# Attention with values from zero-padded rows and row sums from columns of ones; expert rows turned two entries ahead

### What is the reference?

```python
q, k, v = map(to_win, jnp.split(x @ w_qkv, 3, axis=-1))
dots = jnp.einsum('bhwid,bhwjd->bhwij', q, k) * scale + bias        # + window masks
attn = jax.nn.softmax(dots, axis=-1)
out = jnp.einsum('bhwij,bhwjd->bhwid', attn, v)                      # then @ w_out + b_out
...
# experts: two of 16 (first block) or of 8 (second block) per token
h1 = x @ w1[e]; h2 = x @ w2[e]
y = (jax.nn.silu(h1) * h2) @ w3[e]                                    # weighted by the gate
```

### Which lines change?

In attention the transposed rows go into one tile `x_apart` in which each window's rows lie beside zeros; ScalarE writes both copies in one instruction. The values of the two heads of a pair are made by two matmuls of 256 columns from those rows, so that each lands on its own partitions with zeros elsewhere, and ScalarE moves the whole bank instead of VectorE moving quarters. The tile of values has two more columns per pair of heads that hold ones, so the output matmul gives the row sums as well. That matmul is done for each window of a pair by itself, onto the window's own 64 partitions, and VectorE takes the reciprocals from PSUM and normalises 128 partitions at once. In both expert stages the rows of an entry are turned two entries ahead of use instead of one, with two banks and four pairs of high and low tiles, and rows are loaded four entries ahead instead of three.

```diff
-        xt = [sb(f"xt{i}", [P, P]) for i in range(2)]
-        xt_twice = [sb(f"xt_twice{i}", [P, 2, 2, WIN]) for i in range(2)]
+        x_apart = [sb(f"x_apart{i}", [P, 2, 5 * WIN]) for i in range(2)]
-        v_blk = [[sb(f"v_blk{i}{u}", [P, 2, 4, C]) for u in range(2)] for i in range(2)]
+        v_blk = [[sb(f"v_blk{i}{u}", [P, 2, 4, C + 2]) for u in range(2)] for i in range(2)]
...
+                for tile in v_blk[0] + v_blk[1]:
+                    for e in range(2):
+                        nc.gpsimd.memset(tile[e * WIN:(e + 1) * WIN, :, :, C + e:C + e + 1], 1.0)
...
                 u = part - 3
-                pe.wait_ge(xt_spread.sem, xt_spread.count(n))
-                pe.wait_ge(v_kept.sem, v_kept.count(n - 1 + u, 4 - 2 * u))
-                nc.tensor.matmul(v_ps[:], xt_twice[i][:, u].rearrange("p a t -> p (a t)"),
-                                 wv_blk[:], start=True, stop=True).then_inc(v_done.sem, 1)
+                pe.wait_ge(xt_kept.sem, xt_kept.count(n))
+                pe.wait_ge(v_kept.sem, v_kept.count(n - 1 + u, 2 - u))
+                for e in range(2):
+                    own = slice(e * HEAD_DIM, (e + 1) * HEAD_DIM)
+                    last = nc.tensor.matmul(
+                        v_ps[:].rearrange("p (vg ed) -> p vg ed", ed=C)[:, :, own],
+                        x_apart[i][:].rearrange("p e x -> p (e x)")[:, e * 4 * WIN + u * P:e * 4 * WIN + (u + 1) * P],
+                        wv_blk[:].rearrange("p (vg ed) -> p vg ed", ed=C)[:, :, own], start=True, stop=True)
+                last.then_inc(v_done.sem, 1)
...
                 for g in range(4):
-                    last = nc.tensor.matmul(
-                        s_ps[u][:].rearrange("p (v g d) -> p v g d", v=2, g=4)[:, :, g],
-                        pt_sb[u][:, g * P:(g + 1) * P], v_blk[i][u][:, :, g], start=True, stop=True)
+                    for v in range(2):
+                        last = nc.tensor.matmul(
+                            s_ps[u][v * WIN:(v + 1) * WIN, g * (C + 2):(g + 1) * (C + 2)],
+                            pt_sb[u][:, g * P + v * WIN:g * P + (v + 1) * WIN], v_blk[i][u][:, v, g],
+                            start=True, stop=True)
...
         def act_keep_xt(act, n, i):
...
-            nc.scalar.activation(xt[i][:], xt_ps[:, 0:P], ACT.Copy).then_inc(xt_kept.sem, 1)
+            own = x_apart[i][:, :, 0:2 * P].rearrange("p e (u t) -> p e u t", t=P)[:, :, :, 0:WIN]
+            nc.scalar.activation(own, xt_ps[:, 0:P].rearrange("p (u t) -> p u t", u=2).unsqueeze(1)
+                                 .to_broadcast([P, 2, 2, WIN]), ACT.Copy).then_inc(xt_kept.sem, 1)
+
+        def act_keep_v(act, n, i, u):
+            act.wait_ge(v_done.sem, v_done.count(n, u + 1))
+            act.wait_ge(o_done.sem, o_done.count(n - 2))
+            nc.scalar.activation(v_blk[i][u][:].rearrange("p v g x -> p (v g) x")[:, :, 0:C],
+                                 v_ps[:].rearrange("p (vg ed) -> p vg ed", ed=C), ACT.Copy).then_inc(v_kept.sem, 1)
...
-            for a in range(2):
-                nc.vector.tensor_copy(xt_twice[i][:, :, a], src).then_inc(xt_spread.sem, 1)
...
-        def dve_keep_v(dve, n, i, u):
...
-        def dve_sum(dve, n, i, u):
...
-        def dve_normalise(dve, n, i, u):
+        def dve_normalise(dve, n, u):
...
+            o = s_ps[u][:, 0:4 * (C + 2)].rearrange("p (g x) -> p g x", g=4)
+            nc.vector.reciprocal(inv_sum[u][:].rearrange("p (g e) -> p g e", g=4), o[:, :, C:C + 2]
+                                 ).then_inc(sum_done.sem, 1)
+            dve.wait_ge(sum_done.sem, sum_done.count(n, u + 1))
+            nc.vector.tensor_tensor(
+                on_sb[u][:].rearrange("p (g e d) -> p g e d", g=4, e=2),
+                o[:, :, 0:C].rearrange("p g (e d) -> p g e d", e=2),
+                inv_sum[u][:].rearrange("p (g e) -> p g e", g=4).unsqueeze(3).to_broadcast([P, 4, 2, HEAD_DIM]),
+                ALU.mult).then_inc(on_done.sem, 1)
...
@@ act_step
                 act_keep_u(act, m, 1)
+                act_keep_v(act, m, i, 0)
             if has(m - 1):
                 act_keep_pt(act, m - 1, 0)
                 act_keep_pt(act, m - 1, 1)
             if at := unit(4):
                 route.front.act_hi(act, at[0], at[1])
+            if has(m):
+                act_keep_v(act, m, i, 1)
             if has(m - 1):
                 act_keep_ot(act, m - 1)
...
@@ experts_phase
-        x_hi, x_lo = ([sb(f"x_{x}{i}", [P, ROWS], F32R) for i in range(2)] for x in ("hi", "lo"))
+        x_hi, x_lo = ([sb(f"x_{x}{i}", [P, ROWS], F32R) for i in range(4)] for x in ("hi", "lo"))
-        xt_ps = ps("x_t_ps")
+        xt_ps = [ps("x_t_ps0"), ps("x_t_ps1")]
...
-            pe.wait_ge(lo_kept.sem, lo_kept.count(n - 1))
+            pe.wait_ge(lo_kept.sem, lo_kept.count(n - 2))
...
-            act.wait_ge(h2_done.sem, h2_done.count(n - 2))
-            nc.scalar.activation(x_hi[i % 2][:], xt_ps[:, 0:ROWS], ACT.Copy).then_inc(hi_kept.sem, 1)
+            act.wait_ge(h2_done.sem, h2_done.count(n - 4))
+            nc.scalar.activation(x_hi[i % 4][:], xt_ps[i % 2][:, 0:ROWS], ACT.Copy).then_inc(hi_kept.sem, 1)
...
         def sp_step(sp, q, i):
-            if at := at_step(q, i, 3):
+            if at := at_step(q, i, 4):
                 load_x(sp, *at)
             if at := at_step(q, i, 2):
                 load_w(sp, at[0], at[2])
...
-                if g == 0 and (at := at_step(q, i, 1)):
+                if g == 0 and (at := at_step(q, i, 2)):
                     pe_transpose(pe, *at)
```

More of the change, by code:

```diff
@@ L119, in attend @@
         prob = [[sb(f"prob{i}{u}", [P, HEADS * WIN]) for u in range(2)] for i in range(2)]
-        row_sum = [[sb(f"row_sum{i}{u}", [P, HEADS]) for u in range(2)] for i in range(2)]
-        inv_sum = [[sb(f"inv_sum{i}{u}", [P, HEADS]) for u in range(2)] for i in range(2)]
+        inv_sum = [sb(f"inv_sum{u}", [P, HEADS]) for u in range(2)]
         pt_sb = [sb(f"pt_sb{u}", [P, 512]) for u in range(2)]
@@ L131, in attend @@
         loaded = sig("loaded", 0)
+        cleared = sig("cleared", 0)
         a_made = sig("a_made", 0)
@@ L138, in attend @@
         xt_kept = sig("xt_kept")
-        xt_spread = sig("xt_spread", 4)
+        xt_spread = sig("xt_spread", 2)
         v_done = sig("v_done", 2)
-        v_kept = sig("v_kept", 4)
+        v_kept = sig("v_kept", 2)
         u_done = sig("u_done", 2)
@@ L148, in attend @@
         exp_done = sig("exp_done", 2)
-        sum_done = sig("sum_done", 4)
+        sum_done = sig("sum_done", 2)
         pt_done = sig("pt_done", 2)
@@ L152, in attend @@
         o_done = sig("o_done", 2)
-        on_done = sig("on_done", 4)
+        on_done = sig("on_done", 2)
         ot_done = sig("ot_done")
@@ L173, in _ @@
                     nc.gpsimd.memset(tile[:], value)
-                for tile in [a_blk] + xq_blk + v_blk[0] + v_blk[1]:
-                    nc.gpsimd.memset(tile[:], 0.0)
+                for tile in [a_blk] + xq_blk + x_apart + v_blk[0] + v_blk[1]:
+                    nc.gpsimd.memset(tile[:], 0.0).then_inc(cleared.sem, 1)
+                pool.wait_ge(cleared.sem, 9)
+                for tile in v_blk[0] + v_blk[1]:
+                    for e in range(2):
+                        nc.gpsimd.memset(tile[e * WIN:(e + 1) * WIN, :, :, C + e:C + e + 1], 1.0)
             @block.vector
@@ L269, in pe_front @@
                 for h in range(4):
-                    last = nc.tensor.matmul(u_ps[g][:, h * P:(h + 1) * P], a_blk[:, 4 * g + h], xt[i][:],
+                    last = nc.tensor.matmul(u_ps[g][:, h * P:(h + 1) * P].rearrange("p (u t) -> p u t", u=2),
+                                            a_blk[:, 4 * g + h], x_alone(i),
                                             start=True, stop=True)
@@ L275, in pe_front @@
                 pe.wait_ge(u_kept.sem, u_kept.count(n))
+                pe.wait_ge(xt_spread.sem, xt_spread.count(n))
                 pe.wait_ge(on_done.sem, on_done.count(n - 1))
@@ L315, in pe_back, with x_alone @@
                 last.then_inc(y_done.sem, 1)
+        def x_alone(i):
+            return x_apart[i][:, 0, 0:2 * P].rearrange("p (u t) -> p u t", t=P)[:, :, 0:WIN]
         def act_keep_xt(act, n, i):
@@ L319, in act_keep_xt @@
             act.wait_ge(u_done.sem, u_done.count(n - 2))
+            act.wait_ge(v_done.sem, v_done.count(n - 2))
             act.wait_ge(xt_spread.sem, xt_spread.count(n - 2))
-            nc.scalar.activation(xt[i][:], xt_ps[:, 0:P], ACT.Copy).then_inc(xt_kept.sem, 1)
+            own = x_apart[i][:, :, 0:2 * P].rearrange("p e (u t) -> p e u t", t=P)[:, :, :, 0:WIN]
[6 more added lines that the diff above has]
+                                 v_ps[:].rearrange("p (vg ed) -> p vg ed", ed=C), ACT.Copy).then_inc(v_kept.sem, 1)
         def act_keep_u(act, n, g):
@@ L331, in act_exp @@
             act.wait_ge(pt_done.sem, pt_done.count(n - 2))
-            act.wait_ge(sum_done.sem, sum_done.count(n - 2))
```

(45 more changed lines are left out.)

### Where does the old version spend its time?

How to read it: one execution, slowest core, us unless ns; L and a number is a source line. 1 busy time by engine, 2 the same in 40 slices (tenths; PEclk the granted TensorE clock), 3 DMA queues, 4 the chain that set the end, 5 groups by cost and what they waited for, 6 DMA issues and landing times. The chain is left out here.

```text
span 1649.7 us, 30072 instructions
## 1 busy us (share of the span) xinstructions
PE 1126.1 (68%) x7370; PEld 977.2 (59%) x7371; DVE 934.9 (57%) x3311; ACT 566.1 (34%) x1287; POOL 751.3 (46%) x993
## 2 busy tenths in 40 slices
PE   2877777877775166766650544445279999999992
PEld 2655555555553166666540443434179999999992
DVE  2888888888886222322223777777534444444443
ACT  1443433433432022222210655455233333333330
POOL 1325555555555445655550376666613333333331
PEclk9999999999997555555555555555589999999996
DMA  4000000000000333323215121211154444444434
GB/s 144 1 1 27 19 22 26 18 21 26 18 21 29 104 90 92 104 89 94 89 61 172 34 62 45 59 46 53 62 181 166 163 154 153 161 163 156 153 127 160
DMA packets 85148, 138.83 MB, mean 84 GB/s; under 512 B 22950, under 2 KB 58918, under 8 KB 84582
## 3 DMA queue, kind: packets, MB, share of 16 engines
q1 hardware_dynamic: 65432, 109.41, 20.2%
q0 software_dynamic: 17920, 27.04, 5.0%
q10 hardware_dynamic: 1728, 1.60, 0.3%
HBM read 41.58 MB, written 35.49 MB: 47 GB/s over the span
## 5 line engine op out<-in xcount | busy, mean ns | idle before, releaser
L1216 POOL DMA_INDIRECT m_done<-m_y_sb,m_x_in x304 | 291.9, 960 | 438.0 <-DVE m_y_sb L1287 366.0
L1281 DVE TENSOR_TENSOR m_ht<-m_h_ps,m_silu 114x512 f32<-114x512 f32 (+1 forms) x296 | 183.4, 620 | 394.0 <-PE m_h_ps L1241 164.5
L1241 PE MATMUL m_h_ps<-m_x_lo,m_w_now 128*114 128x256 f32 (+1 forms) x1024 | 308.6, 329 | 92.7 <-issue 50.6
L1019 POOL DMA_INDIRECT m_sent<-m_rows,m_slot x256 | 255.2, 997 | 103.9 <-issue 75.0
L1274 ACT ACTIVATE m_silu<-m_h_ps 114x512 f32<-114x512 f32 (+1 forms) x296 | 159.8, 540 | 411.8 <-PE m_h_ps L1241 344.7
L1254 PE MATMUL m_y_ps<-m_w_down,m_ht 114*128 (+1 forms) x2048 | 293.4, 288 | 0.2 <-issue 0.2
L1254 PEld LDWEIGHTS m_y_ps<-m_w_down,m_ht 114*128 114x128 f32 (+1 forms) x2048 | 288.0, 213 | 1.4 <-issue 0.5
L1241 PE MATMUL m_h_ps<-m_x_hi,m_w_now 128*114 128x256 f32 (+1 forms) x1024 | 280.7, 302 | 0.0
L1241 PEld LDWEIGHTS m_h_ps<-m_x_lo,m_w_now 128*114 128x114 f32 (+1 forms) x1024 | 203.8, 199 | 107.4 <-issue 63.3
L1241 PEld LDWEIGHTS m_h_ps<-m_x_hi,m_w_now 128*114 128x114 f32 (+1 forms) x1024 | 206.8, 202 | 0.0
L250 POOL TENSOR_TENSOR t_sb<-t_sb,row_max 128x512 f32<-128x512 f32 x64 | 66.8, 1044 | 194.2 <-DVE row_max L382 194.2
(11 more groups left out here) (197 smaller groups left out, 1935.9 us busy)
## 6 DMA issues: line engine op xcount, KB each, us to landing
m_w_now<-m_w_up_both SPq DMA_DIRECT2D x72, 684.0 KB
m_x_in<-m_sent SPq DMA_DIRECT2D x152, 130.0 KB
m_w_now<-m_w_up_both SPq DMA_DIRECT2D x80, 128.0 KB
m_back<-m_done SPq DMA_DIRECT2D x32, 256.0 KB, 6.1
m_w_up_raw<-in_m_w_up SPq DMA_DIRECT2D x16, 342.0 KB
m_done<-m_y_sb,m_x_in POOLq DMA_INDIRECT x304
m_sent<-m_rows,m_slot POOLq DMA_INDIRECT x256
m_sent<-m_fill_rows SPq DMA_DIRECT2D x1, 2080.0 KB, 6.4
```

The lines of the kernel that those rows point to most:

```text
L1019: nc.gpsimd.indirect_dma_start(out=moe.sent, out_offset=bass.IndirectOffsetOnAxis(ap=slot[i][:, k, t:t + 1], axis=0), in_=rows[i][:, t, k] ...
L1216: nc.gpsimd.indirect_dma_start(out=moe.done, out_offset=bass.IndirectOffsetOnAxis(ap=x_in[i][:, s, 2 * C:2 * C + 1].bitcast(U32), axis=0), ...
L1241: last = nc.tensor.matmul(bank[b][0:hidden, c * ROWS:(c + 1) * ROWS], w_now[i % KEPT][:, at:at + hidden], x[i % 2][:], start=x is x_lo, st ...
L1281: nc.vector.tensor_tensor(ht[k][:], h2_ps[b][0:hidden, 0:WIDE], silu[b][:], ALU.mult).then_inc(h_kept.sem, 1)
```

### How fast was the old version?

| | before |
|---|---|
| time, median of 3 runs (us) | 1652.15 (1650.26 to 1653.73) |
| profiled execution, its own time (us) | 1651.64 |
| its span in the trace (us) | 1649.7 |
| TensorE (PE) busy over the span | 1126.1 us, 68% |
| VectorE (DVE) busy | 934.9 us, 57% |
| ScalarE (ACT) busy | 566.1 us, 34% |
| GpSimd (POOL) busy | 751.3 us, 46% |
| 60 to 540 us: PE, DVE, ACT, POOL busy | 363.92, 392.75, 184.17, 249.72 us of 480 |
| 640 to 900 us: PE, DVE, ACT, POOL busy | 144.68, 76.92, 46.66, 123.12 us of 260; granted TensorE clock 0.50 |
| 1290 to 1600 us: PE, DVE, ACT, POOL busy | 310.00, 141.29, 118.30, 104.65 us of 310; granted clock 1.00 |

### What did the forecast say?

In attention VectorE was taken as busiest, with TensorE waiting for it, and the second expert phase as bound by TensorE. The terms 45 + 6 - 5 + 12 = 58 us gave 1594 us, 8 in 10 between 1562 and 1634.

### Did it help?

New time over old: 1.0192, so slower.

The kernel became slower: 1684.3 us (median of 10 runs, 1673.4 to 1695.92) against 1652.19 us for the kernel before, run beside it (10 runs, 1645.1 to 1662.11). The ratio is 1.0192, 95% interval 1.0156 to 1.0227. The profiled execution of the changed kernel took 1686.49 us, its span is 1684.7 us, 35.0 us more than the span before.

The account below looks back on a forecast made before the run.

Parts of the forecast that it names:

- The term of the first expert stage: First expert phase: turning rows two entries ahead saves about 17 us, of which 12 us is kept.
- the wait on the low halves: First expert phase: TensorE's 12.1 us wait in 200 for the rows' low halves goes, about 17 us over the phase.
- the tighter buffer: First expert phase: row load four ahead needs its buffer's send one entry earlier, weight load behind it; 12 of 17 us kept.
- the strongest case that it made against itself: Output matmuls on 64 partitions cost +67 us, first expert phase stalls 20 us; near 1676 us, slower given 0.08.
- The gain of 17 us: First expert phase: turning two entries ahead removes TensorE's wait for the low halves, about 17 us over the phase.
- The term of 45 us for attention: Attention: TensorE gets back 45 us over 32 images, chiefly from its 51.4 us wait for the normalised outputs.
- The wait for the spread rows: Attention: a shorter TensorE wait for the spread rows adds 6 us of gain.
- The charge of 5 us for the output matmuls: Attention: twice as many output matmuls, half the output partitions, 66 columns instead of 128, cost TensorE 5 us.
- the other half of the case that the forecast made against itself: Attention: each 64-partition output matmul costs as much as one before, 60.6 us doubles, +67 us over 32 images; slower given 0.08.

### Why was the prediction wrong?

**The main cause.** The forecast was a gain of 58 us, 45 of them in attention and 12 in the first expert stage. The kernel is 1.9% slower because rows are loaded four entries ahead with eight row buffers, and each weight load stands behind such a row load on the same queue. The row load waits until the entry that used its buffer has been sent off. With loads three ahead the first matmuls of an entry, which need those weights, hang on the send 7 entries back, with four ahead on the send 6 entries back. SyncE, which issues the loads, waited 48.3 us for sends between 560 and 880 us instead of 3.3, and the first expert stage went from 277.5 to 301.1 us. Loading four ahead alone, put into the kernel before, made it slower by 1.1% (1.0108, 1.0075 to 1.014). In the changed kernel, loading three ahead again brought the ratio to 0.9999, and merely putting the weight load ahead of the row load brought it to 0.9998, with the stage at 274.8 us. The rest of the loss, some 12 to 14 us of the kernel, came only with rows turned two ahead as well as loaded four ahead; why it did is open.

The page "DMA: Bandwidth & Descriptors" of the Trainium skill, section "Anatomy of one DMA — SWDGE (gpsimd) path", says that DMA engines do not wait on semaphores and that any such wait happens on the issuing sequencer before dispatch. The loads here are issued by SyncE and not by GpSimd, and the trace agrees for them: the waits for sends are SyncE's own (48.3 us, 33 times), and in one step the weight load was issued 0.84 us after the row load ahead of it (709.80 and 708.96 us), which came 4.42 us after the send it needed had begun.

**The term of the first expert stage.** The forecast took 17 us off for the wait on the low halves, charged 5 us for the tighter buffer and kept 12. The sign was wrong: the stage lost 23.6 us. The forecast had named this dependence of weight loads on sends, and had put a stall of 20 us from it into the strongest case that it made against itself. The step that failed was to price it at 5 us without counting entries round the loop. Before the change the queue had room (3.3 us of waits for sends); with four ahead alone those waits were 58.2 us, and the stage took 293.8 us. The 40.9 us of waits under "issue" in front of the h matmuls, the first matmuls of an entry, were on the page before. They rose to 53.0 us and fell to 4.6 with the two loads exchanged, so after the change they were waits for weights. Before it the h matmuls started as soon after the weight load as after the change (2.1 us in the median), so they probably waited for weights there too; what made the weights late while the queue hardly waited for sends is not shown.

The gain of 17 us failed as well. With the changed kernel's loads put back to three ahead, the wait for the low halves between 640 and 840 us was gone, but the kernel's ratio was 0.9999 (0.9969 to 1.003): the transposes waited 19.5 us there for their rows instead.

**The term of 45 us for attention.** The forecast took VectorE, busiest with 392.75 of 480 us, for the limit, and gave TensorE back most of the 51.4 us for which it waited on the normalised outputs. VectorE lost 127 us of work, as forecast (132), but with the new attention alone the kernel's ratio is 0.9988 (0.9966 to 1.001). The step that failed is that this wait would shrink and no other would grow: it fell by 12.6 us only, to 38.8, and the wait ahead of the output matmuls grew from 15.0 to 35.7 us. Three things bear on where the gain went; none of them accounts for all of it.

- Much of the work taken away seems to have run in time in which VectorE would have waited. Its wait in front of the routing's `m_stack`, for ScalarE, went from 7.8 to 64.5 us between 80 and 540 us, and in VectorE's program the reciprocals and products stand behind that wait. In the first steps, which have no routing, the gain is there: outputs were transposed every 11.73 us before (at 50.86, 62.59 and 74.32 us) and every 10.10 us after (49.47, 59.57 and 69.67).
- TensorE's clock probably took some of it. The mean granted clock between 60 and 500 us fell from 0.95 to 0.90. One such stretch: TensorE was idle from 308.2 to 312.2 us, waiting for VectorE's normalised outputs, the granted clock went to 0.50 (1.2 GHz of 2.4), and the four score matmuls after it took 3.76 us, where four at 1.00 had taken 1.96 us at 297.96 us. Repeating value matmuls ahead of such idle time, 40 us more work with the expert stages as before, raised the clock to 0.95 and cut a score matmul from 805 to 646 ns. The ratio came to 0.9953 (0.9921 to 0.9985), which overlaps the 0.9988 without repeats, so the gain in time is not shown by itself.
- The copies given to ScalarE were charged nothing. One of them, 0.60 us, stood ahead of the copies of transposed probabilities for which TensorE waits. Moved behind them, on top of the repeats, it cut that wait from 28.4 to 18.0 us, and the ratio was 0.9928 (0.9905 to 0.9951). Both edits together are clear of 0.9988; how much of it is the copy's is not.

The page "TensorE: Matmul & The Clock Gate" of the Trainium skill, section "HAM oscillation — how this bites in real kernels", describes a kernel whose matmul bursts each start at half clock after waiting for a DMA. The trace agrees in kind, with a wait for VectorE instead: 0.50 after the 4.08 us of idle time above.

The image step with routing did not become shorter in the changed kernel: the median distance of the transposed outputs of one image to the next, from the fifth step on, was 15.5 us before and 15.9 after. Which wait would end last once clock and copy are out of the way was not tested.

**The smaller terms.** The wait for the spread rows was gone, as forecast: 5.4 us before, and 0.9 us is left in front of the value matmuls. The charge of 5 us for the output matmuls had the wrong sign: they fell from 60.6 to 40.8 us. That also refutes the other half of the case that the forecast made against itself, in which each matmul on 64 partitions costs as much as one on 128. The value matmuls, doubled in number, were charged nothing; they took 66.4 us instead of 59.9.

### What carries over to other kernels?

Before loading further ahead, count how many entries lie between the release of a buffer and the first work that waits behind that load on its queue; with a fixed number of buffers each step ahead takes one entry off. Where one engine issues several loads in the order of its program, put what is needed soonest first, and what may block last: here that order alone was worth the whole 1.9%. Work removed from the busiest engine is worth only what that engine did while nothing else held it, so look at the waits around the removed instructions, and at TensorE's granted clock after its idle time.

### What did the runs show of the hardware that was not expected?

Sixteen passes of the old output matmuls (128 columns onto 128 partitions, two passes in the trace for each matmul of the kernel) took 2.05 us at 70.91 us; 32 passes of the new ones (66 columns onto 64 partitions) took 1.18 us at 305.92 us, both at a granted clock of 1.00. So halving both sizes cut a pass from 128 to 37 ns.

More matmul work did not lengthen the kernel: with 40 us of repeated value matmuls the mean granted clock rose from 0.89 to 0.95, and the ratio was 0.9953 (0.9921 to 0.9985) against 0.9988 (0.9966 to 1.001) without them.

VectorE's copies of `xq_blk` were preceded four times by 3.3 us or so under "issue" (13.4 us in sum) in the changed kernel, which the copies at that place before did not show. What it is was not tested.
